# Graph block: how the projected rows of the first stage are divided between ScalarE and VectorE

**Profiler page.** The page is one execution under the profiler, slowest core; times in us unless marked ns, Lnnn a source line. Parts: engine busy times, 40 slices in busy tenths (PEclk is TensorE's granted clock), DMA queues, the critical chain, the costliest instruction groups (busy, mean ns, idle before and its releaser), DMA issues. The chain is left out here.

```text
span 4334.7 us, 52574 instructions
## 1 busy us (share of the span) xinstructions
PE 3152.7 (73%) x16064; PEld 2743.8 (63%) x16064; DVE 3076.8 (71%) x6519; ACT 1560.2 (36%) x3484; POOL 2440.7 (56%) x1882
## 2 busy tenths in 40 slices
PE   5493679976666999667679976666999236088990
PEld 4382568865554888556568865655888136088990
DVE  8433888786779888776988786779887386055547
ACT  3370134435422554343245435422554014022222
POOL 1357458886753788777458886752888350500006
PEclk8696889998888999778999987888999565599995
DMA  8433456667763666678446567763666740222214
GB/s 209 114 107 92 135 145 169 165 175 207 210 182 114 167 176 174 179 205 228 123 134 181 166 171 202 215 179 98 177 176 166 155 126 30 66 78 77 77 57 123
DMA packets 423110, 642.78 MB, mean 148 GB/s; under 512 B 217662, under 2 KB 350390, under 8 KB 409556
## 3 DMA queue, kind: packets, MB, share of 16 engines
q0 software_dynamic: 229152, 234.57, 21.1%
q10 hardware_dynamic: 67032, 251.55, 19.8%
q1 hardware_dynamic: 126768, 155.02, 12.8%
HBM read 347.66 MB, written 293.26 MB: 148 GB/s over the span
## 5 line engine op out<-in xcount | busy, mean ns | idle before, releaser
L709 POOL DMA_INDIRECT mix_got<-node_rows_dram,tok_ie x1600 | 2065.0, 1291 | 929.6 <-issue 479.1
L793 DVE SCALAR_TENSOR_TENSOR mix_got<-mix_got,mix_same_in 125x264 f32<-125x264 f32 x1500 | 748.5, 499 | 52.8
L1043 PE MATMUL mix_ps<-mix_w,mix_uT 128*125 128x256 f32 x3200 | 706.2, 379 | 0.0
L1053 PE MATMUL mix_ps<-mix_hT,mix_w 128*128 128x250 f32 x3200 | 703.0, 378 | 0.3 <-ACT mix_uT L1201 0.3
L1043 PEld LDWEIGHTS mix_ps<-mix_w,mix_uT 128*125 128x125 f32 x3200 | 600.3, 188 | 89.2
L1053 PEld LDWEIGHTS mix_ps<-mix_hT,mix_w 128*128 128x128 f32 x3200 | 606.8, 192 | 68.7 <-ACT mix_hT L1120 0.7
L777 DVE TENSOR_TENSOR mix_got<-mix_got 125x512 f32<-125x512 f32 x800 | 549.8, 687 | 125.0 <-ACT mix_got L1078 107.2
L1201 ACT ACTIVATE mix_uT<-mix_ps,mix_b 128x250 f32<-128x250 f32 x800 | 320.5, 472 | 208.2 <-PE mix_ps L1053 207.2
L1860 POOL DMA_INDIRECT coll_got<-ybuf_dram,held_slot x50 | 67.8, 1356 | 482.3 <-PEq L1837 467.4
L1120 ACT ACTIVATE mix_hT<-mix_ps,mix_ln 128x250 f32<-128x250 f32 x400 | 202.7, 565 | 275.3 <-PE mix_ps L938 198.3
L1108 ACT ACTIVATE mix_xhat<-x_X,mix_shifts,mix_rstd 125x256 f32<-125x256 f32 x400 | 219.9, 608 | 218.5 <-DVE mix_shifts L821 126.4
(11 more groups left out here) (334 smaller groups left out, 5648.1 us busy)
## 6 DMA issues: line engine op xcount, KB each, us to landing
edge_out_dram<-mix_got ACTq DMA_DIRECT2D x100, 1904.0 KB
mix_hL<-hT_dram SPq DMA_DIRECT2D x200, 250.0 KB, 3.6
mix_got<-node_rows_dram,tok_ie POOLq DMA_INDIRECT x1600, 4.3
hT_dram<-mix_hT SPq DMA_DIRECT2D x100, 250.0 KB
edge_out_dram<-mix_got ACTq DMA_DIRECT2D x100, 221.0 KB
exp_w<-in_L_ffn_w_dram ACTq DMA_DIRECT2D x16, 1024.0 KB
mix_w<-in_L_mix_W_dram ACTq DMA_DIRECT2D x8, 1024.0 KB, 9.2
exp_tok<-buf_dram SPq DMA_DIRECT2D x32, 246.0 KB
```

The source lines that it names most:

```text
L709: pool.indirect_dma_start(got[:, b, c, 0:D + HEADS], None, dram["node_rows"], bass.IndirectOffsetOnAxis(ap=ie[:, e:e + 1], axis=0)).then_i ...
L793: edge.link(dve.scalar_tensor_tensor(out=got[:, b, c, 0:D + HEADS], in0=past, scalar=same_in[:, s % 2, c:c + 1], in1=got[:, b, c, 0:D + HE ...
L1043: last = pe.matmul(tok(ps[6 + g.b])[:, t, :], uT[:, g.b, f, t * P:(t + 1) * P], w2[:, f, :], start=(f == 0), stop=(f == FC - 1))
L1053: last = pe.matmul(feat(ps[2 + f // 2])[:, f % 2, :], w1[:, kc, f * 128:(f + 1) * 128], hT[:, g.b, kc, :], start=(kc == 0), stop=(kc == KC ...
```

**Old kernel.**

| what | value |
|---|---|
| time, median of 3 runs (lowest to highest) | 4334.63 us (4328.65 to 4348.06) |
| the profiled execution: its time, its span | 4336.41 us, 4334.7 us |
| PE, DVE, ACT, POOL busy in the span | 73%, 71%, 36%, 56% |
| DVE busy in 60:90, 90:120, 120:150 | 29.26, 29.33, 25.35 us of 30 each |
| DVE busy in 150:180 | 1.96 us of 30 |
| ACT busy in 60:90, 90:120, 120:150 | 12.15, 8.65, 3.35 us of 30 each |
| granted clock of TensorE in 60:90, 90:120, 120:150 | 0.77, 0.54, 0.74 |

**Task.**

```python
edge_index = jnp.stack([src, dst])
xn = _layernorm(x, axis=-1)
x = x + _L0_gnn_ref(xn, edge_index, W, att_src, att_dst, bias, gamma, beta) + _L0_mix_ref(xn[None], ...)[0]
x = x + _L0_ffn_ref(_layernorm(x, axis=-1)[None], gate_w, gate_b, w1, b1, w2, b2)[0]

def _L0_gnn_ref(x, edge_index, W, att_src, att_dst, ...):
    xh = (x @ W).reshape(N, H, D)
    a_src = jnp.einsum('nhd,hd->nh', xh, att_src)
    a_dst = jnp.einsum('nhd,hd->nh', xh, att_dst)
    ...
```

**Change tried.**

`SHARE`, the number of tiles whose projected rows ScalarE takes out of PSUM, goes from 20 to 40 of 50. VectorE's loop runs over the tiles from `SHARE` on, so it now copies the last ten tiles. The chunk counts are spread over the tiles from `SHARE` to 43: two or three stood in front of each of the tiles 20 to 43 before, and now 12 or 13 stand in front of each of the tiles 40 to 43. The 50 statistics of normalised rows are spread over ten tiles, five at each.

```diff
-    SHARE = 2 * NT // 5
+    SHARE = 4 * NT // 5
```

**After the run.** The kernel needs nearly the same time, 0.42% less.

| | before | after |
|---|---|---|
| time, median of 20 runs (lowest to highest) | 4338.62 us (4328.65 to 4348.06) | 4321.19 us (4313.94 to 4330.03) |
| the profiled execution: its time, its span | 4336.41 us, 4334.7 us | 4325.76 us, 4323.0 us |
| VectorE's last work in the first stage ends | 146.02 us | 144.61 us |
| the next stage begins | 177.84 us | 160.75 us |

The ratio is 0.9958, with a 95% interval of 0.9949 to 0.9967: 0.42% faster, 17 to 18 us, where 7 us were forecast. The first stage alone became 177.84 - 160.75 = 17.1 us shorter. (The two spans differ by only 11.7 us, because the rest of the program took 4156.9 us in the one execution and 4162.3 in the other. Single executions differ by that much, so the medians and the end of the first stage are what is compared here.)

What follows compares the result with a forecast made beforehand. VectorE was taken to bound the first stage; 148 + 5.9 + 9.2 + 7.7 put its end at about 171 us against 177.84, 7 us less, later stages just shifting: 4327 us, range 4315 to 4341.

Steps and rivals of the forecast that it cites:

- VectorE's end: First stage: 20 copies fewer take 7 us off, the wait for tile 40 adds 9, so VectorE ends about 148 us.
- this tail: After VectorE's end only two of six row stores remain; the stage ends about 171 us against 177.84, 7 us gained.
- VectorE's load gains nothing by itself: First stage: VectorE's end moves by -7 + 9 us, to about 148, so no gain on the engine itself.
- a wait of about 9 us for tile 40: VectorE is done near 75 us, tile 40 is in PSUM near 84, with 38 counts stuck behind the wait.
- The forecast's way to a slower kernel: TensorE at lower clock, 60 to 84 us: tile 40 comes 23 us later, about 4350 us; slower by over 0.5%: 0.04.
- issue of the last pair of row stores: SyncE queue after VectorE's end: the two remaining row stores take 5.9 us; six took 17.56 us before.
- issue of the attention-term stores: SyncE queue, end of the first stage: the two stores of attention terms take 9.2 us, from 9.19 us before.
- last issue to the next stage: End of the first stage: 7.7 us from the last store's issue to the start of the next stage.

**Why the direction and the mechanism were right, and the forecast gain was less than half of the measured one.**

**The main cause.** The end of the first stage was set by the SyncE queue, not by VectorE's load. Before, the last sums and the rows of 30 tiles all went out after 139 us, one behind the other, with the 8 to 9 us of attention-term stores behind them; from VectorE's end to the next stage it was 31.8 us. With the change the sums and 20 of those tiles leave from 100.6 us on, while VectorE counts, and that tail is 16.1 us. The stage ends at 160.75 instead of 177.84 us, and the kernel's time is 0.42% (0.33 to 0.51%) lower. Of these 17.1 us, 15.7 are the shorter tail and 1.4 VectorE's earlier end (144.61 instead of 146.02). The prediction had named this tail as the place of the gain, with 7 us. With the change kept but those stores held back to about 139 us, the tail was 31.3 us and the time that of the kernel before (ratio 0.9999, 0.9989 to 1.0009): the whole gain hangs on when these stores leave.

**VectorE's load gains nothing by itself: right.** The prediction said that 20 copies fewer would be paid back by a wait of about 9 us for tile 40, expected near 84 us. The trace has tile 40's copy at 83.83 us after a wait of 9.02 us. With 20 operations (6.6 us) put back ahead of that wait, it shrank to 2.31 us, and from tile 40 to the end of the stage nothing changed (76.76 against 76.92 us).

**TensorE keeps its pace: right.** The forecast's way to a slower kernel was TensorE falling to the lower clock level between 60 and 84 us. It was granted 1.00 there, the 2.4 GHz level, with PE busy 28.54 of 30 us; before, it was 0.77, with PE busy 21.86 of 30 us. The row gives the busy us of PE, PEld (weight loads), DVE, ACT and POOL, then the granted clock, the DMA share and GB/s:

```profile
60.00:90.00 30.00, 28.54 (x152) 22.92 (x150) 20.37 (x41) 28.37 (x74) 11.59 (x2) 1.00 0.63 194
```

**The terms that were mis-sized.** The prediction put the end of the stage at 148 + 5.9 + 9.2 + 7.7 = 171 us; it is 160.75. That the forecast time of 4327 us is yet only 6 us from the measured 4321.19 is in part luck: the prediction started from 4334.63 us, the median of 3 runs, and that of 20 runs is 4 us higher.

| term | forecast | measured | difference |
|---|---|---|---|
| VectorE's end | 148 | 144.61 | -3.4 |
| issue of the last pair of row stores | 5.9 | 0.94 | -5.0 |
| its start: with the last row copy (143.95), not at VectorE's end | 0 | -0.66 | -0.7 |
| issue of the attention-term stores | 9.2 | 8.06 | -1.1 |
| last issue to the next stage | 7.7 | 7.75 | 0 |

- *The store pair, 5 us.* The step that failed was to take a third of 17.56 us as the price of a pair. That price contained waiting: those pairs were issued while earlier transfers were still under way (DMA share 0.88 to 0.97). On a queue that has been idle such a pair takes 0.94 us, in the changed kernel and again with work put back on VectorE and with GpSimd kept busy. Right behind the sums a pair took 7.73 us in the changed kernel and 8.31 us before. With the old division of the tiles and only the stores' order changed, the last pair followed the start of the sums by 6 us and took 6.02 us. The Trainium skill (DMA: Bandwidth & Descriptors, section "Issuing engines are not separate DMA queues") calls the sequencer's time to start a DMA usually small relative to the DMA itself; the 0.94 us agree with that, beside some 4.7 us for the pair's 1.32 MB at the 278 GB/s of 140 to 150 us before (an estimate); the 6.02 us behind other stores do not.
- *VectorE's end, 3.4 us.* The forecast took 7 us off VectorE's end for the copies and added 9 for the wait for tile 40; that was right as far as it went, but there was a third term. From its first count to its end VectorE took 84.6 instead of 85.8 us: 9.0 more for the wait, 3.2 less for the third term, and so some 7 less for the copies. Before, a small VectorE instruction on the 50 counts (L376) took 3.34 us, from 136.09 to 139.43; a sum on GpSimd ran from 128.36 to 139.38. After, that sum was over at 100.53, and the instruction took 0.18 us: 3.2 us that the forecast had left in. With GpSimd made busy again the instruction took 6.10 us and ended 0.05 us after GpSimd's sum, so this wait is shown and not only inferred. The Trainium skill (SBUF — State Buffer, section "SBUF: two separate sides") describes a wait of this kind: VectorE and GpSimd share one pair of ports as an exclusive lock, held for a whole instruction, and VectorE needs it in its two-port modes and for two SBUF inputs. The 6.10 us agree; that this instruction was in such a mode is not visible in the trace.

**The store order alone.** In the kernel before, with only the rows of tiles 20 to 39 stored ahead of the last sums, the ratio was 0.9974 (0.9963 to 0.9984) and the stage 9.0 us shorter. A good half of the gain in the stage was thus to be had without moving a single copy. By the traces the rest comes from the sums being early as well, which empties the queue ahead of the last pair and leaves GpSimd idle when VectorE comes to its small instruction; no run changed that alone. GpSimd's third sum starts at 89.52 instead of 128.36 us, since the normalisation on ScalarE that it waits for is no longer held back by VectorE's emptying of the PSUM banks.

**What to carry to other kernels.**

When a stage ends in a row of stores, ask which of them could leave earlier: work that moves to another engine can pay by what it sets free in the queue, though the engine it was taken from ends at the same time. Do not take the issue time of a store from a stretch in which earlier stores of its queue are still under way: here a pair of stores took 6 to 8 us there, and a pair of the same size 0.94 us on an idle queue. And a small VectorE instruction that takes microseconds is worth a look at what GpSimd does in the same stretch.

**What the runs showed of the hardware.**

- Issuing a pair of row stores (1250 rows of 1056 B) took 0.94 us on an idle queue, in three traces; right behind 2500 KB of other stores 7.73 us, and 6.02 us where it began 6 us after the start of these. Three pairs behind each other took 17.56 and 17.97 us.
- The two stores of attention terms (6250 rows of 32 B, 195 KB) took 7.75 to 9.19 us of issue in all six traces, behind one pair on an otherwise idle queue as well as behind three. After the change this is half of the 16.1 us between VectorE's end and the next stage.
- VectorE instructions beside a GpSimd sum differ: a 125x50 `tensor_scalar` took 6.10 us instead of 0.18, while the 125x800 counts kept 1.05 us. The same loss stands near the start of the stage in both kernels and is not touched by the change (5.44 us before, on L129). After, it falls on L154, and GpSimd's first sum (33.88 to 39.50 us) ends with it:

```profile
34.08 5.45 DVE L154 TENSOR_SCALAR prep_mean<-prep_mean 125x20 f32<-125x20 f32 x1
39.45 0.17 DVE L155 SCALAR_TENSOR_TENSOR prep_var<-prep_var 125x20 f32<-125x20 f32 x1
```
